# Routing two chunks earlier, loading expert weights during attention and placing twelve tiles of rows there

## What was changed

The chunks 1 and 2 are routed at the end of their own iteration, behind the scores of the next chunk, as chunk 3 was before; chunk 0 stays in the middle of chunk 1. Twelve instead of ten tiles of rows are scattered during the attention. Six of the eight weight loads are issued by SyncE during the attention, into memory that is no longer, or not yet, used there; for that the order of the attention's buffers changes and `w_all` is placed first. The shared expert's results go through 12 buffers, of which five are used twice. The loop has 161 tiles.

```diff
-NT = (TP * TOPK - E) // 128 + E + 1
+NT = (TP * TOPK - E) // 128 + E
-PLACED = 10
+PLACED = 12
+def load_weights(nc, engine, d, moe, i):
+    engine.dma_start(moe.w_all[:, UNITS * i:UNITS * i + UNITS, :].rearrange("p e n -> p (e n)"),
+                     d["w_exp"][i]).then_inc(moe.w_loaded, 16)
 # relative_attention: buffers (inhi, inlo, qkvb0, qkvb1, hT, hTl, xn) reordered behind
+        sb("w_first", [128, 2 * UNITS, WU])
 # SyncE
+                for i in range(2):
+                    load_weights(nc, sp, d, moe, i)
                 for c in range(NCH - 1):
                     sp.wait_ge(x2_ready, c * B + B)
                     regroup_rows(nc, sp, moe, c)
+                    if c == 2:
+                        sp.wait_ge(qkv_full, NCH * B)
+                        load_weights(nc, sp, d, moe, 2)
+                        load_weights(nc, sp, d, moe, 5)
+                        sp.wait_ge(ctx_ready, (NCH - 1) * B + 1)
+                        load_weights(nc, sp, d, moe, 3)
+                        load_weights(nc, sp, d, moe, 4)
 # TensorE, chunk(c)
                         if c > 1:
-                            pe.wait_ge(moe.keyed, c - 1)
+                            pe.wait_ge(moe.keyed, c)
                         turn_chunk(c + 2)
...
-                    if 0 < c < NCH - 1:
+                    if c == 1:
                         rank_pairs(nc, pe, moe, c - 1, tb[:, 1, :])
                     project_output(3)
...
                     if ahead:
                         project(c + 2, 3)
-                    if c == NCH - 2:
+                    if 0 < c < NCH - 1:
                         rank_pairs(nc, pe, moe, c, tb[:, 1, :])
 # VectorE, chunk(c)
-                    if 0 < c < NCH - 1:
+                    if c == 1:
                         dve.wait_ge(lg_read, c + 1)
                         choose_experts(nc, dve, moe, c - 1, step)
                     if ahead:
                         low(c + 2)
-                    if c > 0 and more:
+                    if c == 1:
                         weigh_experts(nc, dve, moe, c - 1, step)
                         find_slots(nc, dve, moe, c - 1, step, tb[:, 1, :])
...
                         scores(c + 1, p * -1 + 1, step)
-                    if c == NCH - 2:
+                    if 0 < c < NCH - 1:
                         dve.wait_ge(lg_read, c + 2)
                         choose_experts(nc, dve, moe, c, step)
                         weigh_experts(nc, dve, moe, c, step)
                         find_slots(nc, dve, moe, c, step, tb[:, 1, :])
 # experts
-        ST, SY = PT, 5
+        ST, SY = PT, XBUF
+        TWICE = ST - SY
+        def s_slot(t):
+            return (t - ST) % SY
 # ScalarE: shared_out(t) stores from s_y[0:n, s_slot(t), :]; a wait only for t >= SY
-                for i in range(2):
-                    load_weights(i)
+                for i in range(6, E // UNITS):
+                    load_weights(nc, act, d, moe, i)
                 shared_act(0)
                 for t in range(ST):
                     if t + 1 < ST:
                         shared_act(t + 1)
-                    if t % 2 == 0 and 2 + t // 2 < E // UNITS:
-                        load_weights(2 + t // 2)
 # SyncE: fetch(0) waits for the stores of the seven buffers used once,
 # fetch(7) to fetch(11) for the second store of the five others
```

More of the change, by code:

```diff
@@ L1101, in __init__ @@
         self.loaded = sem("loaded")
+        self.w_loaded = sem("w_loaded")
         self.filled = sem("filled")
@@ L1294, in relative_attention @@
         B_POS, B_Q, R_R = 0, 2, 4
-        in_rows = sb("in_rows", [2, 2, QKVB])
+        sb("w_first", [128, 2 * UNITS, WU])
+        inhi = sb("inhi", [128, KC, QKVB], F32R)
+        inlo = sb("inlo", [128, KC, QKVB], F32R)
+        BUF = 3 * C + 3 * H + B * (QKVB - H)
+        qkvb1 = sb("qkvb1", [CH, BUF])
+        in_rows = sb("in_rows", [2, 2, QKVB])
+        bias_hl = sb("bias_hl", [2, QKVB], F32R)
+        hT = sb("hT", [128, KC, BLKP], F32R)
+        hTl = sb("hTl", [128, KC, BLKP], F32R)
+        xn = sb("xn", [CH, B, C])
+        qkvb0 = sb("qkvb0", [CH, BUF])
         out_row = sb("out_row", [128, C])
         pick = sb("pick", [2, 2])
-        bias_hl = sb("bias_hl", [2, QKVB], F32R)
         ones2 = sb("ones2", [2, 128], F32R)
@@ L1305, in relative_attention @@
         qrr_all = sb("qrr_all", [128, KC, 128])
-        inhi = sb("inhi", [128, KC, QKVB], F32R)
-        inlo = sb("inlo", [128, KC, QKVB], F32R)
         stats = sb("stats", [CH, TILES, 6])
@@ L1314, in relative_attention @@
         warm = sb("warm", [CH, 2])
[L1315 to L1320, removed]
         prod = sb("prod", [CH, B, B, C])
@@ L1384, in buffer @@
         def buffer(p):
-            return qkvb[:, bass.ds(p, 1), :].rearrange("p i n -> p (i n)")
+            return (qkvb0, qkvb1)[p][:]
         def weighted_values(engine, p, t):
@@ L1929, in experts @@
         acc, acc2, xt, shared_w = moe.acc, moe.acc2, moe.xt, moe.shared_w
-        w_all = sb("w_all", [128, E, WU])
+        sb("w_room", [128, E, WU])
+        w_all = moe.w_all
         counts = sb("counts", [E, 1])
@@ L1947, in experts @@
         y = sb("y", [128, YBUF, C])
-        s_silu, s_up, s_y, s_h = y[:, 0:2, :], y[:, 2:4, :], rows[:, XBUF - SY:XBUF, 0:C], xT[:, 0:2, :]
+        s_silu, s_up, s_y, s_h = y[:, 0:2, :], y[:, 2:4, :], rows[:, :, 0:C], xT[:, 0:2, :]
         s_hT = early[:, 0:4 * 128].rearrange("p (t e) -> p t e", t=2)
         x_cols = xt[:].rearrange("p k t n -> p k (t n)")
+        TWICE = ST - SY
+        def s_slot(t):
+            return (t - ST) % SY
         def bank(name):
@@ L1961, in experts @@
         ps_rank, ps_small, ps_spare = ps_h[1], ps_x[1], ps_x[0]
-        w_loaded = sem("w_loaded")
         chain = sem("chain")
@@ L1980, in experts @@
         s_out = sem("s_out")
-        s_stored = [sem(f"s_stored{i}") for i in range(SY)]
+        s_stored = [sem(f"s_stored{i}") for i in range(TWICE)]
+        s_once = sem("s_once")
         fetched = [sem(f"fetched{i}") for i in range(XBUF)]
@@ L2010, in fetch @@
                 def fetch(n, at):
-                    if XBUF - SY <= n < XBUF:
-                        i = n - (XBUF - SY)
-                        sp.wait_ge(s_stored[i], 16 * ((ST + SY - 1 - i) // SY))
+                    if n == 0:
+                        sp.wait_ge(s_once, 16 * (SY - TWICE))
+                    if SY - TWICE <= n < SY:
+                        sp.wait_ge(s_stored[n - (SY - TWICE)], 32)
                     if n >= XBUF:
@@ L2146, in _ @@
                 pe.wait_ge(sched_ready, 1)
-                pe.wait_ge(w_loaded, 16 * (E // UNITS))
+                pe.wait_ge(moe.w_loaded, 16 * (E // UNITS))
                 e = {}
@@ L2167, in _ @@
             def _(act):
-                def load_weights(i):
-                    act.dma_start(w_all[:, UNITS * i:UNITS * i + UNITS, :].rearrange("p e n -> p (e n)"),
-                                  d["w_exp"][i]).then_inc(w_loaded, 16)
                 def shared_act(t):
@@ L2192, in shared_out @@
                     if t >= SY:
-                        act.wait_ge(s_stored[t % SY], 16 * (t // SY))
+                        act.wait_ge(s_stored[s_slot(t) - (SY - TWICE)], 16)
                     n = placed_rows(t)
-                    nc.scalar.activation(s_y[0:n, t % SY, :], ps_y[0][0:n, 0:C], ACT.Copy).then_inc(s_out, 1)
+                    nc.scalar.activation(s_y[0:n, s_slot(t), :], ps_y[0][0:n, 0:C], ACT.Copy).then_inc(s_out, 1)
                     act.wait_ge(s_out, t + 1)
-                    act.dma_start(acc[128 * t:128 * t + n, :], s_y[0:n, t % SY, :]).then_inc(s_stored[t % SY], 16)
-                for i in range(2):
-                    load_weights(i)
+                    act.dma_start(acc[128 * t:128 * t + n, :], s_y[0:n, s_slot(t), :]).then_inc(
+                        s_stored[s_slot(t) - (SY - TWICE)] if s_slot(t) >= SY - TWICE else s_once, 16)
+                for i in range(6, E // UNITS):
+                    load_weights(nc, act, d, moe, i)
                 shared_act(0)
@@ L2248, in add_rows @@
                         pool.wait_ge(moe.filled, 96)
-                        for i in range(SY):
-                            pool.wait_ge(s_stored[i], 16 * ((ST + SY - 1 - i) // SY))
+                        pool.wait_ge(s_once, 16 * (SY - TWICE))
+                        for i in range(TWICE):
+                            pool.wait_ge(s_stored[i], 32)
                     if n >= SUMS:
@@ L2360, in build @@
         moe = Moe(nc, ctx)
+        with nc.sbuf_tensor("w_all", [128, E, WU], F32) as moe.w_all:
+            pass
         relative_attention(nc, d, h0, early, early_loaded, moe, out)
```

## The computation

```python
B, N, C, H = 4, 512, 256, 16
E, TOPK, EGROUPS, KGROUPS, INNER = 32, 8, 4, 2, 128
h = token_attention(x)                       # (4, 513, 256)
h = h + relative_attention(layernorm(h))     # each of 513 columns attends over the 4 rows of the batch
x2 = layernorm(h)
scores = sigmoid(x2 @ gate_w.T)
choice = scores + gate_bias                  # best 2 of 4 groups of experts, by the sum of their top two
topk_idx, topk_w = best_8_of(choice)         # weights: scores, normalised, times 2.5
final = sum over the 8: topk_w * down(silu(gate(x2)) * up(x2))
h = h + final + shared_down(silu(shared_gate(x2)) * shared_up(x2))
```

## The kernel as it stood

| | us |
|---|---|
| median of three runs (lowest, highest) | 1071.46 (1065.32, 1072.05) |
| the profiled execution, its own time | 1063.22 |
| the profiled execution, its span | 1061.3 |
| choice of the last chunk's experts begins, after the attention (chain of waits) | 632.41 |
| first scatter in the experts' stage (timeline of GpSimd) | 633.04 |
| last scatter in the experts' stage begins (timeline of GpSimd) | 704.35 |
| first routed matmul, `e_gu` line 2123 (chain of waits) | 716.35 |
| merge of the sums begins, line 2264 (chain of waits) | 1035.33 |
| the routing of chunk 3 on VectorE, 587.54 to 597.07 (timeline) | 9.5 |

### One profiled run, no edit

The page is one execution under the profiler, slowest core; times in us unless marked ns, Lnnn a source line. Parts: engine busy times, 40 slices in busy tenths (PEclk is TensorE's granted clock), DMA queues, the critical chain, the costliest instruction groups (busy, mean ns, idle before and its releaser), DMA issues. The chain is left out here.

```text
span 1061.3 us, 14808 instructions
## 1 busy us (share of the span) xinstructions
PE 861.5 (81%) x4013; PEld 539.8 (51%) x4013; DVE 558.5 (53%) x1351; ACT 420.9 (40%) x1060; POOL 485.5 (46%) x370
## 2 busy tenths in 40 slices
PE   4789999989998947898985479569989889899950
PEld 3544434434433325555652347448867666676630
DVE  4566756685687248569888823004444334344310
ACT  2125545465465623244343033224444444444420
POOL 5011002012000025320756857746887878778872
PEclk9659959998999878698596559879999999999985
DMA  5524204204200031001244449987888888888978
GB/s 174 130 95 134 68 2 153 71 2 146 57 4 2 2 113 38 0 17 53 107 132 143 138 136 364 353 285 145 146 153 146 144 144 148 145 145 147 150 94 161
DMA packets 85253, 126.97 MB, mean 120 GB/s; under 512 B 18036, under 2 KB 68532, under 8 KB 83446
## 3 DMA queue, kind: packets, MB, share of 16 engines
q0 software_dynamic: 30624, 44.95, 23.3%
q1 hardware_dynamic: 48325, 63.43, 22.2%
q10 hardware_dynamic: 6225, 17.63, 5.0%
HBM read 70.28 MB, written 67.30 MB: 130 GB/s over the span
## 5 line engine op out<-in xcount | busy, mean ns | idle before, releaser
L891 DVE TENSOR_REDUCE a_mx<-a_mb 128x1 f32<-128x512 f32 x256 | 163.2, 684 | 81.6 <-PE a_mb L456 77.0
L2253 POOL DMA_INDIRECT moe_sum<-e_y,e_rows x108 | 167.7, 1553 | 40.8 <-issue 22.5
L718 ACT ACTIVATE a_probs<-a_tb 128x512 f32<-128x512 f32 x256 | 137.0, 595 | 95.1 <-PE a_tb L475 94.6
L2123 PE MATMUL e_gu<-e_w_all,e_xT 128*128 x648 | 170.0, 385 | 0.3 <-DVE e_xT L2326 0.3
L1247 POOL DMA_INDIRECT moe_rows<-m_prow,m_pslot x104 | 110.1, 1059 | 75.8 <-DMA m_pslot<-moe_tok_slot 37.7
L2332 DVE SCALAR_TENSOR_TENSOR e_hid<-e_gu,e_rows,e_silu 128x128 f32<-128x128 f32 x162 | 56.8, 351 | 141.9 <-ACT e_silu L2217 141.9
L2123 PEld LDWEIGHTS e_gu<-e_w_all,e_xT 128*128 128x128 f32 x648 | 110.1, 189 | 9.8 <-issue 0.8
L2253 POOL DMA_INDIRECT out<-e_y,e_rows x54 | 84.0, 1555 | 34.7 <-ACT e_y L2229 22.7
L456 PE MATMUL a_mb<-a_k_op,a_q_op 48*128 48x512 f32 x256 | 85.1, 525 | 15.6 <-DVE a_mx L891 10.5
L2142 PE MATMUL e_y<-e_w_all,e_hidT 128*128 x324 | 96.8, 381 | 0.0
L2326 DVE COPY e_xT<-e_x 128x256 f32<-128x256 f32 x162 | 68.7, 424 | 47.5 <-PE e_x L2112 46.4
(11 more groups left out here) (309 smaller groups left out, 1442.4 us busy)
## 6 DMA issues: line engine op xcount, KB each, us to landing
e_rows<-moe_rows SPq DMA_DIRECT2D x162, 146.0 KB, 3.3
e_w_all<-in_w_exp ACTq DMA_DIRECT2D x8, 1536.0 KB, 19.0
a_parts<-a_split SPq DMA_DIRECT2D x16, 512.0 KB, 3.0
a_q_op<-a_parts SPq DMA_DIRECT2D x96, 64.0 KB, 2.6
a_k_op<-a_parts SPq DMA_DIRECT2D x84, 64.0 KB, 2.3
moe_rows<-in_fill SPq DMA_DIRECT2D x33, 146.0 KB
out<-moe_sum POOLq DMA_DIRECT2D x8, 520.0 KB, 9.7
moe_sum<-in_zero SPq DMA_DIRECT2D x1, 2208.0 KB
```

What stands on the lines that cost most here:

```text
L718: nc.scalar.activation(probs[:, c % 2, 2 * pl + e, :], tb[i % 3][:], ACT.Exp, scale=SCALE).then_inc(t_freed, 1)
L891: V.tensor_reduce(mx[:, G % 2, e, pl, c:c + 1], mb[i % 3][:], AX_X, ALU.max).then_inc(m_freed, 1)
L2123: m = nc.tensor.matmul(ps_gu[n % 2][:, 0:2 * INNER], xT[:, n % 3, 128 * k:128 * k + 128], w_all[:, bass.ds(e, 1), 2 * INNER * k:2 * INNER ...
L2253: nc.gpsimd.indirect_dma_start((out, acc, acc2)[n % SUMS][:], bass.IndirectOffsetOnAxis(ap=rows[:, n % XBUF, C + E:C + E + 1].bitcast(I32) ...
```

## A guess before measuring

The bound was taken to lie between the relative attention's end and the first routed tile, with shared-expert store waits and GpSimd's scatters. The sum -25 + 14 - 2 = -13 us gave 1058 us, range 1042 to 1074.

## Measured

New time over old: 1.0083, so slower.

The change made the kernel slower: 1076.36 us median of 20 runs, against 1068.33 us of the kernel before in 20 runs, a ratio of 1.0083 with a 95% interval of 1.0054 to 1.0112. The profiled execution took 1068.01 us, with a span of 1066.0 us.

The account below looks back on a forecast made before the run.

Parts of the forecast that it names:

- The experts' stage: From the stage's start to the first routed matmul: about 59 us, where it was 84, so 25 us less.
- One tile fewer in the loop: In the expert loop: one tile fewer gives back 2 us.
- The moved routings: In the attention: moving two routings costs 6 us net each, 12 us in all.
- A routing at the end of a chunk: On VectorE, behind the scores: adds 9.5 us and a wait like the 1.85 us for the logits.
- The middle of the next chunk: On VectorE: still waits for TensorE without the routing; the net cost is taken as 6 us per moved routing.
- The moved scatters: At the attention's end: 16 scatters moved ahead end just after it, beside 9.4 MB of weights, costing 2 us more.
- The strongest way to the other side: Attention: both routings fully exposed, 23 us, and scatters outlasting it by another 10; 33 us against 27, about 1077 us.

## Review

### Why the prediction missed

The prediction was 1058 us, in 1042 to 1074; the kernel took 1076.36 us and was slower, not faster. The main cause of the slowdown is that the routing of chunks 1 and 2 was moved to the end of their own iterations: with these two put back and the rest of the change kept, the kernel took 1062.16 us, 0.993 times the time of the kernel before (interval 0.989 to 0.997). Two terms of the sum failed, the cost of the moved routings and that of the moved scatters. Stretches below are counted from VectorE's last layer-norm statistics of chunk 1, up to which it does the same work in both kernels.

- **The experts' stage: right, counted from its own start.** From its start to the first routed matmul it was to take 59 instead of 84 us, because the shared expert's two waits for stores go and 40 scatters are left instead of 56. It took 61.6 instead of 84.3 us, and ended with the last scatter's landing and a first fetch of 3.1 us.
- **One tile fewer in the loop: right.** The loop took 317.0 instead of 319.0 us in the two profiles; 2 us were forecast.
- **The moved routings: the first step that failed.** "I take 6 us net per moved routing, 12 in all": measured were 20.9 us in the attention. With the two routings alone put into the kernel before, its attention grew by the same amount (from 137.7 to 158.5 us, up to the last gate score) and the kernel took 1.020 times its time (interval 1.011 to 1.029, 18.3 us). With only the routings put back in the changed kernel the attention took 135.4 us.
- **Where the 12 us were mis-sized.** A routing at the end of a chunk was priced at 9.5 us and a wait of 1.85 us. The 9.5 us held, the wait didn't. Chunk 1's routing took 15.9 us from the end of the scores to the next softmax (520.41 - 504.47), of which 6.30 us were the wait for the gate scores; chunk 2's took 13.8 us, with a wait of 4.06 us. TensorE still projects for a later chunk there, and the scores come behind that; the 1.85 us came from chunk 3, where nothing is left to project. Both waits could be read in the trace before, where the gate scores of these chunks were ready 6.2 and 3.9 us behind the end of the next chunk's scores. Before, 0.5 us lay between scores and softmax.
- **What came back.** The middle of the next chunk should have become shorter by about half of that. Chunk 2's did, from 27.6 to 19.6 us between first softmax sum and last statistics. Chunk 3's didn't: 23.9 us before and 23.8 us after, though the 9.5 us of routing were gone from it. TensorE had run out of work during the moved routing, for 3.84 and 5.55 us ahead of and behind the ranking, and its granted clock in this stretch was 0.50 (1.2 GHz), where it had been 0.85 on average. The four matmuls of one output projection then took 2.03 us instead of 1.11. With TensorE kept busy by matmuls of no use during the routings, the clock in the stretch was 1.00 (2.4 GHz) and the stretch took 17.2 us. So the routing in the middle had cost VectorE little, since it lay beside the projections, and the projections had been fast, since TensorE came to them from other work: with the two routings put back, chunk 3's middle took 22.7 us with the routing in it, at a clock of 0.87. The page "TensorE: Matmul & The Clock Gate" of the Trainium skill, section "What's actually happening", says that "the default state is throttled, and activity releases the throttle"; this trace agrees, with 0.50 behind the idle stretch and 1.00 where it was filled. The trace before had such a stretch as well: behind the routing of chunk 3, which already lay at a chunk's end, chunk 4's middle took 24.2 us at 0.50.
- **The moved scatters: the second step that failed.** They were to outlast the attention by 2 us; GpSimd was drained 11.4 us behind the other engines. Chunk 3's rows came later with its routing: GpSimd waited 15.27 us for them, then had 24 scatters of 1.27 us left at 623.3 us, and 8.0 us more passed from the end of the last one until its queue was drained. But late rows are only a part: with the two routings put back GpSimd waited 10.8 us for rows in all, where it was 25.4, and was still drained 20 us behind the last gate score. GpSimd's 136 scatters are one chain, from the first rows up to the loop. It took 202.8 us before, and GpSimd stood idle in it for only 20.4 us (12.8 for rows, 7.6 at the end of the attention), so that little could be won there; with the routings put back it took 205.2 us, and moving 16 scatters over the border had taken nothing off it. In the changed kernel it took 216.2 us, with its longer waits for rows. So the forecast of 25 us less in the stage and 2 us more ahead of it, 23 us net, came out as 11.3 us, counted from the last gate score to the first routed matmul (73.4 instead of 84.7 us).
- **By the timed runs this step weighs more.** Without its 12 us for the routings the forecast was 25 us less. With the routings put back the kernel took 7.5 us less than before (1062.16 against 1069.66), so that moving them cost 14.2 us there (1076.36 against 1062.16). With the two routings alone moved the kernel took 1087.92 us, so that the rest of the change gained 11.6 us on top of them. In either order the routings come nearer to their 12 us than the rest to its 25.
- **What the late end of GpSimd isn't.** The 11.4 us by which GpSimd was drained behind the other engines aren't a loss of their own: with ten tiles placed instead of twelve the experts' stage began 10 us earlier, but the first routed matmul came 7.6 us later. The timed runs don't contradict this, but can't decide it: 1.012 times the time of the kernel before (1.005 to 1.020), where the whole change took 1.008 times (1.005 to 1.011).
- **The strongest way to the other side: it happened.** The prediction named it with 33 us lost (23 in both routings, 10 in the scatters) against 27 gained, and 1077 us; measured in the profiles were 20.9 + 11.4 = 32.3 us lost and 22.7 + 2.0 = 24.7 us gained. That 1077 comes so near 1076.36 is in part luck: the sum started from 1071.46 us, where the kernel before has a median of 1068.33 us in 20 runs, and of the 28.8 us that the two routings cost at the chunks' ends 8.1 came back, where that sum had 23 and nothing back. It had a chance of 0.12 for slower by over 1%, and 0.31 for within 1%, where the result lies.

The early loads didn't slow the attention's other engines: with all six of them, twelve placed tiles and the routings back, the last gate score came after 135.4 us, no later than in the kernel before (137.7). One thing stays open: with TensorE kept busy the timed runs were level with the kernel before (ratio 0.9999, 0.9958 to 1.0039), 0.8% better than the changed kernel, while the profiled execution had won only 1.5 us of the attention, because the useless matmuls delayed a ranking by 4.3 us and the wait for that chunk's gate scores was 3.0 us longer.

### What to carry to other kernels

Before work is moved out of the middle of a chain, ask what it was covering: the wait behind it in the trace (2.11 us here) is only what it left uncovered. Here 9.5 us of routing went from chunk 3's middle, and the other engines' chain still took 23.8 us from softmax to statistics, at half of TensorE's clock behind two standstills. Take the price of a moved piece of work from the place where it will stand: the wait for the gate scores was 6.30 and 4.06 us at the two new places, not the 1.85 us of a third. And work of one engine that is moved ahead of a border is gained only if that engine has time there: 16 scatters left the experts' stage, but GpSimd's whole chain of 136 took 205.2 us instead of 202.8 with the routings put back. The block of the attention ended for all engines with GpSimd's drained queue (661.9 us, where ScalarE was through at 650.5), so scatters placed ahead of such an end are to be counted up to there and not to their own end.

### What the runs showed of the hardware

In the changed kernel two standstills of TensorE, 3.84 and 5.55 us with 1.4 us of a ranking between them, were followed by a stretch of 24.2 us at a granted clock of 0.50, though projections ran in it. With the standstills filled by useless matmuls, the same stretch had 1.00 and took 17.2 us. At the end of a block GpSimd was drained only 6.7 us (kernel before, ten placed tiles) and 8.0 us (twelve) behind the end of its last indirect DMA; the median landing of such a DMA took 2.8 us. Chunk 1's last statistics came at 491.4 us in the changed kernel and at 505.8 us in the one with ten placed tiles, which has the same instructions up to there; this spread is larger than the whole effect of the change, and only stretches counted from a common row could be compared.
